# Two sequence mixers with adaptive norms: the feed-forward norm without a shifted copy, its scale and offset moved into the first weights

## The diff under test

The feed-forward norms (numbers 2 and 3 of each sample) take their input `y1T` without a shifted copy: one matmul with the centring matrix whose rows of the upper features are zero, and a second, accumulated on top, whose rows of the lower features are zero, over 255 columns of `y1T` and one column to the right. These two matrices are a new input, `halves`. The norm's scale `lg` is multiplied into the first weights, `w_1g = lg * w_1`, four times on POOL, and its offset goes through twelve one-column matmuls and one addition on DVE into a new bias, `b_1 = w_1 lb + b1`, once in the kernel. The step on DVE that applied scale and offset is left out of these norms. The norm's output `xn` goes into the first matmuls. All four order strings are new. The copies ahead of the q, k and v products stay.

```diff
 
 ORDER = {
     "pe": (
-        "aaaaasaasaatstbtbttvtstbbttvstbbtbtbtvtstaaataaatvstaatatatvtsatatatvtbbatabtbatvtabtbatsvabbabsbttb"
-        "bvbbtaabbtbbvsbbaasatatvtabtbavabbaaabbaaabbaabbabbaabbsbbaabbsbbttsvtbbtsvtaaatavtabbtavaabbabaabab"
-        "bbbbb"),
+        "aaaaasaasatatsbtbttvbtbstbtbtvtstbtbtvtsataataaatvtsatatatstavtattvtatabtaatbatvatbbatbavsabbbabsbtt"
+        "bbvbtbbtabavbbaasbbasttatvatavaababbbababaabbaababbbabbabbsbbaabstbstbbtvstaatvtaatvatavbbbbababaaab"
+        "bbbabb"),
...
-        "lllnlnnnnnnnnnnnnnnnaaaannnnbbbbnnnnaaaabbnnnbbnnnnn"),
+        "lnnnnnwlnnlwnnnnlnnnnnaaaanwwnnnbbbbnnnnaaaabbnbbnnnnnnn"),
 }
...
@@ -129,6 +129,7 @@
     p = np.arange(P)
     head_q = (p[:, None] // DK % QG == np.arange(QG)[None, :]) * -DK ** -0.5
     lnmats = np.concatenate([centre, mean, head_q], axis=1).astype(np.float32)
+    halves = np.concatenate([np.where(p[:, None] < P // 2, centre, 0), np.where(p[:, None] < P // 2, 0, centre)], axis=1)
 
     half = np.arange(0, DH, 2, dtype=np.float32)
     inv_freq = (1.0 / 10000.0 ** (half / DH)).astype(np.float32)
...
@@ -181,6 +183,8 @@
         w_ol = sb("w_ol", [P, DEPTH, HL // 2, D])
         w_1 = sb("w_1", [P, DEPTH, 2, NHC * P])
         w_2 = sb("w_2", [P, DEPTH, NHC, D])
+        w_1g = sb("w_1g", [P, DEPTH, 2, NHC * P])
+        b_1 = sb("b_1", [P, DEPTH, 2 * NHC])
         cols = sb("cols", [P, DEPTH, 3 + 2 * NHC])
         bias = sb("bias", [P, 2])
         silu = sb("silu", [P, 3, NS])
...
@@ -336,6 +343,14 @@
                                 qks[:, l, :, hi:hi + DH // 2], ALU.mult).then_inc(tabled, 1)
                         yield
 
+            def gains():
+                pool.wait_ge(L["w_1"], 16)
+                pool.wait_ge(L["cols"], 16)
+                for l in range(DEPTH):
+                    for g in range(2):
+                        nc.gpsimd.tensor_scalar(w_1g[:, l, g, :], w_1[:, l, g, :], cols[:, l, 0:1], None, ALU.mult).then_inc(w1_scaled, 1)
+                        yield
+
             def norms():
                 for i in range(0, NC, 2):
...
@@ -479,7 +494,11 @@
             def ln(s, n, src):
 
                 xc, var = at(s, n)
-                mm(xc[:, 0:T], centre, src, start=True, stop=True).then_inc(S["ln_xc"][s], 1)
+                if n < 2:
+                    mm(xc[:, 0:T], centre, src, start=True, stop=True).then_inc(S["ln_xc"][s], 1)
+                else:
+                    mm(xc[:, 0:T], centre_by_half[:, 0:P], src, start=True, stop=False)
+                    mm(xc[:, 1:T], centre_by_half[:, P:2 * P], src[:, 0:T - 1], start=False, stop=True).then_inc(S["ln_xc"][s], 1)
                 yield
                 if (s, n) == (0, 0):
                     warm(WARM[1])
@@ -543,11 +562,23 @@
             def enter(s):
                 yield from project(s, 0)
                 need("res", s, 1)
+                if s == 0:
+                    pe.wait_ge(L["w_1"], 16)
+                    pe.wait_ge(L["cols"], 16)
+                    for l in range(DEPTH):
+                        for k in range(2 * NHC):
+                            at_k = T + 2 * NHC * l + k
+                            last = mm(D1[s][:, at_k:at_k + 1], w_1[:, l, k // NHC, k % NHC * P:(k % NHC + 1) * P], cols[:, l, 1:2],
+                                      start=True, stop=True)
+                    last.then_inc(b1_ps, 1)
+                    yield
                 yield from ln(s, 1, x1T[s][:])
 
             def qkv(s, l):
-                need("sh", s, 2 + 4 * l)
+                need("sh", s, 2 + 2 * l)
                 pe.wait_ge(L["w_qkv"], 16)
+                if s == 0:
+                    pe.wait_ge(b1_sb, 1)
 
                 def product(t, c, bank):
                     return mm(bank[s], hs[s][:, t * P:(t + 1) * P], w_qkv[:, l, c * UW:(c + 1) * UW], start=True, stop=True)
@@ -584,17 +615,18 @@
             def mlp(s, l):
                 need("l_qkT", s, NU * (l + 1))
                 yield from project(s, 1 + l)
-                need("sh", s, 4 + 4 * l)
-                yield from ln(s, 2 + l, hs[s][:])
-                need("ln_h", s, 3 + l)
-                pe.wait_ge(L["w_1"], 16)
+                need("res", s, 2 + l)
+                pe.wait_ge(L["halves"], 16)
+                yield from ln(s, 2 + l, y1T[s][:])
+                need("ln_xn", s, 3 + l)
+                pe.wait_ge(w1_scaled, 2 * (l + 1))
 
                 steps, result = mlp_places(s, l)
                 for k, blocks in enumerate(steps):
                     if k == 2 and not spread(s, l):
                         need("gg", s, NHC * l + 2)
                     for g, c, place in blocks:
-                        last = mm(place, w_1[:, l, g, c * P:(c + 1) * P], hT[s][:], start=True, stop=True)
+                        last = mm(place, w_1g[:, l, g, c * P:(c + 1) * P], xn[s][:], start=True, stop=True)
                     last.then_inc(S["w1_ps"][s], 1)
                     yield
                 pe.wait_ge(L["w_2"], 16)
@@ -719,12 +751,13 @@
 
             def mlp(s, l):
                 yield from ln(s, 2 + l)
+                act.wait_ge(b1_sb, 1)
                 if not spread(s, l):
                     need("w1_ps", s, NHC * l + 2)
                 for c in range(NHC):
                     src, ready = mlp_place(s, l, 1, c)
                     need("w1_ps", s, ready)
-                    A(gg[s][:, c, :], src, ACT.Gelu, bias=cols[:, l, 3 + NHC + c:4 + NHC + c]).then_inc(S["gg"][s], 1)
+                    A(gg[s][:, c, :], src, ACT.Gelu, bias=b_1[:, l, NHC + c:NHC + c + 1]).then_inc(S["gg"][s], 1)
                 yield
                 nc.scalar.preload_act_table_set("natural_log_exp_and_others")
                 yield
@@ -842,9 +875,12 @@
                     yield
 
 
-            def ln(s, n, g, b, shifted=False):
+            def ln(s, n, g=None, b=None, shifted=False):
                 need("ln_rstd", s, n + 1)
                 V_.tensor_tensor(xn[s][:], at(s, n)[0][:, 0:T], rstd[s][:], ALU.mult).then_inc(S["ln_xn"][s], 1)
+                if n >= 2:
+                    yield
+                    return
                 need("ln_xn", s, n + 1)
                 h = D // 2
                 if shifted:
@@ -885,6 +921,12 @@
                                         ).then_inc(S["res"][s], 1)
                 yield
                 yield from ln(s, 1, mods[:, 4, s:s + 1], mods[:, 3, s:s + 1], shifted=True)
+                if s == 0:
+                    dve.wait_ge(b1_ps, 1)
+                    dve.wait_ge(L["cols"], 16)
+                    V_.tensor_tensor(b_1[:], D1[s][:, T:T + DEPTH * 2 * NHC].rearrange("p (l c) -> p l c", l=DEPTH), cols[:, :, 3:],
+                                     ALU.add).then_inc(b1_sb, 1)
+                    yield
 
             def qkv(s, l):
                 def sums(n):
@@ -933,14 +975,13 @@
             def mlp(s, l):
                 need("wo_ps", s, 2 + l)
                 V_.tensor_tensor(y1T[s][:], D0[s][:, 0:T], (yT if l else hT)[s][:], ALU.add).then_inc(S["res"][s], 1)
-                need("res", s, 2 + l)
-                shift(s, y1T)
-                yield
+                yield
+                yield from ln(s, 2 + l)
                 dve.wait_ge(L["cols"], 16)
-                yield from ln(s, 2 + l, cols[:, l, 0:1], cols[:, l, 1:2])
+                dve.wait_ge(b1_sb, 1)
                 last = l == DEPTH - 1
                 if last:
-
+                    need("ln_xn", s, 3 + l)
                     V_.tensor_scalar(rest_out[s], y1T[s][:], cols[:, l, 2:3], mods[:, 5, s:s + 1], ALU.add, ALU.mult
                                      ).then_inc(S["res2"][s], 1)
                     need("res2", s, l + 1)
@@ -951,7 +992,7 @@
                     need("w1_ps", s, ready)
 
                     need("gg", s, NHC * l + (c + 1 if spread(s, l) else NHC))
-                    V_.scalar_tensor_tensor(u[s][:, c, :], src, cols[:, l, 3 + c:4 + c], gg[s][:, c, :],
+                    V_.scalar_tensor_tensor(u[s][:, c, :], src, b_1[:, l, c:c + 1], gg[s][:, c, :],
                                             ALU.add, ALU.mult).then_inc(S["u"][s], 1)
                     yield
                 result = mlp_places(s, l)[1]
```

More of the change, by code:

```diff
@@ L85 @@
     "pe": (
-        "aaaaasaasaatstbtbttvtstbbttvstbbtbtbtvtstaaataaatvstaatatatvtsatatatvtbbatabtbatvtabtbatsvabbabsbttb"
-        "bvbbtaabbtbbvsbbaasatatvtabtbavabbaaabbaaabbaabbabbaabbsbbaabbsbbttsvtbbtsvtaaatavtabbtavaabbabaabab"
-        "bbbbb"),
+        "aaaaasaasatatsbtbttvbtbstbtbtvtstbtbtvtsataataaatvtsatatatstavtattvtatabtaatbatvatbbatbavsabbbabsbtt"
+        "bbvbtbbtabavbbaasbbasttatvatavaababbbababaabbaababbbabbabbsbbaabstbstbbtvstaatvtaatvatavbbbbababaaab"
+        "bbbabb"),
     "act": (
-        "aaaaaaeaeeeaekeebebeekeceebbbbekeceebeebkeceeeekceeaeakeceaaekeeacaaaakcaaacaeabebebbebbbbbbbbbbeeae"
-        "aeaabbaaaababaaaaabbbbababbeeebbbeebbeeeaaaabbbb"),
```

(24 more changed lines are left out.)

## The program it belongs to

```python
def shift_token(t):
    t1, t2 = jnp.split(t, 2, axis=-1)
    t2 = jnp.pad(t2, ((0, 0), (1, 0), (0, 0)))[:, :-1]
    return jnp.concatenate([t1, t2], axis=-1)

def _layer(x, wqkv, qs, ksc, wo, lg, lb, w1, b1, w2, b2):
    h = shift_token(x)
    qkv = h @ wqkv                      # 8 heads of 64; local attention, window 64
    ...
    x = x + o @ wo
    h = shift_token(x)
    mu = h.mean(-1, keepdims=True)
    var = h.var(-1, keepdims=True)
    h = (h - mu) / jnp.sqrt(var + 1e-05) * lg + lb
    h = h @ w1 + b1                     # 128 -> 2 x 341
    a, g = jnp.split(h, 2, axis=-1)
    h = a * jax.nn.gelu(g, approximate=False)
    return x + h @ w2 + b2

h = _layernorm(x) * (1 + ca) + sa       # ca, sa, ga ... from silu(c) @ wmod, one vector for each sample
x = x + ga * _L0_attn_ref(h, Wq, Wk, Wv, Wo)
h = _layernorm(x) * (1 + cb) + sb
x = x + gb * _L0_ffn_ref(h, ...)        # _layer twice
```

## The kernel as it stood

| | before |
| --- | --- |
| time, median of 3 runs | 186.87 us (186.7 to 187.47) |
| the profiled execution's own time | 187.58 us |
| its span, slowest core | 185.8 us (cores: 181.4 to 185.8) |
| PE busy | 159.8 us, 86%, 1266 matmul instructions |
| DVE busy | 130.9 us, 70% |
| ACT busy | 125.8 us, 68% |
| POOL busy | 56.0 us, 30% |
| chain of waits, by engine | PE 52%, DVE 27%, ACT 9%, issue 4%, DMA 4%, POOL 2% |

### Its profile

One profiled execution on the slowest core, in us unless ns is written; L12 is line 12 of the kernel. 1 busy time (PEld: TensorE's weight loads), 2 busy tenths in 40 slices (PEclk: granted clock), 3 DMA queues, 4 the chain that ended last, 5 costly groups with the idle time before them and its releaser, 6 DMA issues.

```text
span 185.8 us, 3816 instructions; the slowest of 8 cores (181.4 to 185.8 us)
## 1 busy us (share of the span) xinstructions
PE 159.8 (86%) x1266; PEld 108.8 (59%) x1266; DVE 130.9 (70%) x494; ACT 125.8 (68%) x402; POOL 56.0 (30%) x82
## 2 busy tenths in 40 slices
PE   6699969899999999987969769989998677988863
PEld 4474545547755658764548457645646566876641
DVE  0127897686489677969799962754989988886462
ACT  2334999976797974397853963479779874743763
POOL 0060775463633350224321350002022442440000
PEclk9855999999999999999999987999999978999999
DMA  6998600000000002000020000000200200000000
GB/s 135 270 318 310 229 4 0 0 0 4 0 5 0 0 2 60 2 0 5 0 56 4 0 0 0 4 0 2 56 2 0 60 0 0 4 0 4 2 28 28
DMA packets 2963, 7.39 MB, mean 40 GB/s; under 512 B 512, under 2 KB 1280, under 8 KB 2816
## 3 DMA queue, kind: packets, MB, share of 16 engines
q1 hardware_dynamic: 2656, 6.63, 11.8%
q10 hardware_dynamic: 288, 0.53, 1.2%
HBM read 5.84 MB, written 0.26 MB: 33 GB/s over the span
## 4 chain that ended last, share of the span: by engine, by line
PE 52%; DVE 27%; ACT 9%; issue 4%; DMA 4%; POOL 2%; ACTq 0%; DVEq 0%; POOLq 0%
PE ps_t L433 9%; PE ps_v L453 6%; PE ps_d L553 6%; DVE prob_local L803 5%; PE ps_d L536 5%; DVE rot L924 4%; PE ps_d L597 4%; PE ps_s L402 4%; PE ps_d L519 4%; DMA wmod<-in_wmod 4%; PE ps_v L473 3%; PE ps_s L418 3%; DVE probT L823 3%; DVE rot L270 3%; DVE prob_causal L788 2%
## 5 line engine op out<-in xcount | busy, mean ns | idle before, releaser
L630 ACT ACTIVATE prob_causal<-prob_causal,nmx_causal 128x128 f32<-128x128 f32 x64 | 28.3, 448 | 8.1 <-DVE nmx_causal L788 8.0
L345 POOL TENSOR_TENSOR prob_causal<-prob_causal,inv_causal 128x256 f32<-128x256 f32 (+1 forms) x32 | 25.7, 826 | 25.8 <-DVE inv_causal L830 25.8
L823 DVE COPY probT<-ps_t 128x384 f32<-128x384 f32 (+1 forms) x40 | 24.2, 605 | 12.1 <-PE ps_t L433 11.9
L638 ACT ACTIVATE prob_local<-prob_local,nmx_local 128x128 f32<-128x128 f32 x64 | 24.8, 393 | 3.7 <-DVE nmx_local L803 3.6
L351 POOL TENSOR_TENSOR prob_local<-prob_local,inv_local 128x512 f32<-128x512 f32 x16 | 16.6, 1039 | 34.3 <-DVE inv_local L834 34.3
L553 PE MATMUL ps_d<-w_qkv,hs 128*128 128x512 f32 x48 | 23.9, 608 | 0.4 <-ACT raw L695 0.3
L361 POOL TENSOR_TENSOR raw<-raw,rn 128x256 f32<-128x256 f32 x16 | 9.5, 612 | 39.5 <-DVE rn L911 39.5
L803 DVE CUSTOM_DVE_ANT_0 prob_local<-ps_s,masks,rn 128x128 f32<-128x128 f32 x64 | 18.3, 343 | 2.5 <-PE ps_s L418 2.4
L433 PE MATMUL ps_t<-tables,prob_causal 128*128 128x128 f32 x96 | 16.6, 282 | 2.4 <-DVE probT L823 2.4
L433 PEld LDWEIGHTS ps_t<-tables,prob_causal 128*128 128x128 f32 x96 | 10.7, 140 | 13.3 <-issue 11.2
L578 PE MATMUL ps_d<-tables,rot 128*128 128x128 f32 x64 | 15.1, 277 | 3.4 <-DVE rot L270 3.2
(11 more groups left out here) (110 smaller groups left out, 344.4 us busy)
## 6 DMA issues: line engine op xcount, KB each, us to landing
w_qkv<-in_wqkv SPq DMA_DIRECT2D x1, 1536.0 KB, 13.8
vl<-vl SPq DMA_DIRECT2D x8, 128.0 KB, 2.3
w<-in_w SPq DMA_DIRECT2D x1, 768.0 KB, 15.8
w_v<-in_wv SPq DMA_DIRECT2D x1, 512.0 KB, 7.8
w_oa<-in_wo_a SPq DMA_DIRECT2D x1, 512.0 KB, 9.6
w_ol<-in_wo_l SPq DMA_DIRECT2D x1, 512.0 KB, 14.8
wmod<-in_wmod ACTq DMA_DIRECT2D x1, 384.0 KB, 6.6
w<-in_w SPq DMA_DIRECT2D x1, 384.0 KB, 16.0
```

Of the source, the lines that this page charges most:

```text
L345: last = nc.gpsimd.tensor_tensor(p, p, inv[0][:, two, t:t + 1].broadcast_to(p.shape), ALU.mult)
L630: A(p[:, cols], p[:, cols], ACT.Exp, scale=-1.0, bias=nmx[0][:, slot, t:t + 1], accum_out=sums[0][:, slot, t:t + 1]).then_inc(exped, 1)
L638: A(p[:, cols], p[:, cols], ACT.Exp, scale=-1.0, bias=nmx[1][:, slot, b:b + 1], accum_out=sums[1][:, slot, b:b + 1]).then_inc(exped, 1)
L823: V_.tensor_copy(probT[m][:, i % NPT[m], :], ps_t[:, 0:n]).then_inc(kept, 1)
```

## Measured

New time over old: 1.0525, so slower.

The changed kernel takes 197.23 us (median of 4 runs, 196.02 to 198.65) where the kernel before took 187.09 us in the same session. The ratio is 1.0525 with a 95% interval of 1.0421 to 1.0630: slower by 5%. Where a median and a ratio of this document do not match, single disturbed runs are in the first and left out of the second.

The account below looks back on a forecast made before the run. TensorE was taken to limit from 52 to 72 us, latency from 160 us to the end. Added matmuls, +2.2 us, less 1.3 us for the norms gave about +0.9 us: 187.6 us, range 185.0 to 189.8.

Parts of the forecast that it names:

- its own sum: Whole kernel: +2.2 us for added matmuls less 1.3 us for the norms, about +0.9 us.
- the likeliest of the three: Whole kernel's time: slower by over 0.5% 0.42, within 0.5% 0.26, faster by over 0.5% 0.32.
- the new orders: All order strings: they can move the sum either way; no size was given.
- The norms: Four feed-forward norms: copies and scale-and-offset step go, a 0.43 us matmul comes; 1.0 to 1.5 us credited in all.
- The twelve one-column matmuls: Behind the wait for the first residual: 24 instructions, 2.6 us on TensorE with next to no slack, counted as 2.2 us.
- The multiplications on POOL: Four multiplications on GpSimd, busy 30% of the span: they cost nothing or some tenths.
- the credit of 1.3 us: Four feed-forward norms: the saving entered in the sum, from a credit of 1.0 to 1.5 us.

## Looking back

### Why the prediction was right in its direction and wrong in its size

The kernel went from 187.09 to 197.23 us, ratio 1.0525 (1.0421 to 1.0630). The forecast was 187.6 us, with 185.0 to 189.8 as its range and 0.42 for slower; it lies 0.7 us above the 186.87 us of before, where its own sum gave 0.9. Slower was the likeliest of the three, but two steps failed, by 6.8 and by 6.5 us: the new orders were not priced at all and cost 6.8 us by themselves, and the new work was summed to +0.9 us and cost 7.4 us by itself, in the old orders. So the right direction was in part luck: the sum had it from the one-column matmuls alone.

**The new orders were taken as free to go either way, with no price.** With the new order strings on the unchanged work of before, the kernel took 194.03 us, ratio 1.0364 (1.0346 to 1.0383): 6.8 us, with nothing of the new norm. The new strings for the last feed-forwards alone gave 1.0309, those for the first 80 us alone 1.0076. In the tail they put sample 1's Ln and Exp between sample 0's GELUs and the preload of their common table. Two loads of 1.28 us then stand on the chain, and the preload behind them is useless. In the changed kernel these are at 181.87 and 183.66 us. Exchanging two letters of ACT's string took one load's time, 1.3 us, out of that stretch of the trace, though the time of the whole, 1.0448, was not told apart. In the middle, between the two samples' first local-attention residuals, cores with the same 3.4 us at half clock took 15.3 us before, 19.0 with the old work in the new orders and 19.7 to 20.0 in the changed kernel. Which single letter does it there was not tried.

The Trainium skill, page "ScalarE: Activation LUTs", section "Table sets: the hidden batching unit", says that Ln followed by Exp costs one load, as both are in one set. The trace agrees where the preload by hand stands ahead of them, and shows two loads of 1.28 us where the loads were put in automatically. The same page, section "What ACT_TABLE_LOAD costs", gives about 1283 ns for a load and 1380 ns more for a drain. The first is what the trace has; of the second nothing is seen, as Ln starts at 183.17 us behind a load that ran from 181.87 for 1.28 us, and here the measurement decides.

**The norms were credited with 1.0 to 1.5 us.** Each of the four was to save its copies and its scale-and-offset step, 1.0 us, against 0.43 us for the second centring matmul. The copies and the step did leave, and that matmul did cost 0.43 us. But the norm alone, in the old orders, took 1.2% more, ratio 1.0121 (1.0056 to 1.0185). The change also put a wait for the new bias in front of GELU. It is fulfilled long before (the bias is written at 60.3 us, the first GELU waits behind 110 us), yet with it the wait for the first weights' matmuls comes ahead of GELU's automatic table load, which no longer runs beside them. Moving that one line ahead of the norm took 1.0% from the kernel with all of the new work in the old orders: 1.0400 became 1.0299. On cores with equal time at half clock the wait is worth 2.8 us in three stretches, which is all that the norm alone had lost there: from one sample's first local-attention residual to the other's 13.7 us before, 15.0 with the norm alone and 13.7 with the wait moved, and from the first sample's last one to the end 19.2, 20.2 and 18.8; the stretch between these gave 0.1 us. The kernel with the norm alone and the wait moved was not run, but with the wait in place it took in these stretches what the full new work took, within 0.02 us. So the norm itself comes out near nothing, and the credit of 1.3 us was too high as well: PE had stood idle for the copies at two of the four centring matmuls only, 0.17 and 0.27 us. In the new orders the wait was not moved, so what it costs there is open.

**The twelve one-column matmuls were priced at 2.2 us.** They take 2.62 us on the chain, as 24 instructions of 0.11 us said. In the old orders they cost 2.15%, 4.0 us. The term that was left out is the clock behind them. With them every core fell to half clock for 3.4 or 6.8 us between 30 and 103 us, and with the norm alone none did. In the changed kernel PE was filled with one-column work, and soon after it the granted clock went from 1.00 to 0.50 on seven of the eight cores, at 51.9 to 55.1 us; in the kernel before no core was below 1.00 between 30 and 103 us. Between the two samples' first residuals the core that kept its clock took 30.3 us, the six with 3.4 us at half clock 31.8 to 31.9 and the one with 6.8 us 33.4. So 3.4 us at half clock cost 1.6 us there. Taken off the 3.8 us that the matmuls added to the same stretch in the old orders (31.60 us against 27.78), it leaves 2.2 us for the matmuls themselves, an estimate, and just the price of the prediction. In the new orders leaving the matmuls out gave 195.69 us, ratio 1.0450, only 0.75% less and within the interval of the changed kernel. There they delayed the second residual by only 0.7 us at full clock, and the clock falls in many places without them.

**The multiplications on POOL were to cost nothing or some tenths.** The difference between the ratios with them (1.0400) and without (1.0336) is 1.2 us, but the intervals overlap. From the second sample's first residual to the first local-attention residual, the one core that stayed at full clock took 24.06 us with them and the cores without them 23.44, so by themselves they cost 0.6 us and this term was about right. On the other seven cores 3.4 us at half clock came there too and made it 25.5 to 25.7 us; without them four cores had such a stretch later.

**The parts do not add.** Work alone 4.0%, orders alone 3.6%, both 5.25%. Of the 9.8 us of the whole, the stretches at equal clock account for 6.5 us from the first residual on, by work, loads and waits. The rest goes with the clock: after the first 30 us the cores were at half clock for 5.2 us on average before and 11.5 us after, and as at most half of such time is lost, the 6.3 us more are worth up to 3.2 us, an estimate. Stretches at half clock came up at different places in the different orders, and what in an order brings them on was not shown.

### What to carry to other kernels

A fixed order of steps belongs to the timing that it was made for: run a new order on the old work first, and price it like any other term of the sum. To separate the clock from the rest, compare the time between two fixed events on cores with the same time at half clock. Look at ACT's compiled order around every table load: a function placed between a GELU and the preload by hand brings its own loads, and a fulfilled wait in front of a GELU can turn a load that ran ahead into one that runs behind. Very short matmuls are to be priced with the clock that PE gets after them, not by their own time alone.

### What was not expected of the hardware

One program, eight cores, and spans from 188.9 to 194.2 us in one execution of the changed kernel, with the mean granted clock between 0.938 and 0.982. The clock is not all of that: two cores whose time at half clock differs by 6.9 us ended 5.2 us apart, and 2.2 us of it stood before either of them had any. Between fixed events, cores of one kernel that had no half clock in between agree within 0.03 us.

PE counted as fully busy did not keep the clock: on core 6 of the changed kernel it was busy for all of the 4 us from 51 to 55 us, with one-column matmuls and then short matmuls of the attention, and in the next 4 us 0.57 was granted. Core 3 did the same work 2.3 us earlier and was just as busy, for all of the 4 us from 48.7 to 52.7 us, and its clock stayed at 1.00 in the next 4 us.
